# Two graph layers on 3,125 nodes and 100,000 edges: the node stages rebuilt on tiles of 128 consecutive nodes

### What is the reference?

```python
def layer(x, a, es, sh, src, dst):              # a: one number per node, sh: four per edge
    w  = silu(es @ fc1) @ fc2                   # 192 weights for each edge
    f0, f1 = x0 @ Wl_s * a, x1 @ Wl_v * a       # the table, 160 columns for each node
    sc = (x0 @ Wsc_s * a, x1 @ Wsc_v * a)       # the self part
    e0, e1 = f0[src], f1[src]                   # gathered, one row for each edge
    mid = products of w, e0, e1 and sh          # 4 x 96 columns for each edge
    s, v = segment_sum(mid, dst)                # s: 96, v: 3 x 96; layer 0 divides by the count
    alpha, out_s, out_v = s @ Wa * a, s @ W2_s * a, v @ W2_v * a
    return sc + alpha * out                     # layer 0
    # layer 1: cos(angle) * sc + sin(angle) * out, angle = 0.1 * alpha
x = layernorm(x + layer0(x))
x = layernorm(x + layer1(x))
```

### What was edited?

Tile i is now nodes 128 i to 128 i + 127, 25 tiles in 7 groups of four (the last has one), and the group with one tile comes first. TensorE takes its weights straight from `acc` (a column slice is contiguous now), DVE reads the products from PSUM, and `stage`, `Z`, `v_g`, `sq_g` and `xn_g` are gone. Mean and variance come from `bn_stats` and `bn_aggr` on DVE; ScalarE applies scale and offset. The input columns are split 128 + 32 instead of 64 + 96, with block-diagonal weights, and the table (F) and the self part (Y) are separate products: each is 128 columns and 32 columns for a tile. All F products come first, all Y products after them, in the head and in the middle. The products of the sums stay 66 and 3 x 32 columns for a tile in layer 0; in layer 1 they are 65 and 3 x 32, with 25 more products of one column that give all alphas at once, so that the angles are worked out once, on DVE, instead of five times on POOL. In layer 0 `acc` is cleared again group by group, not at once. The loops over node groups are unrolled. The edge loops are unchanged.

```diff
-NT = 25
-NP = N // NT
 P = 128
+NP = 128
+NT = -(-N // NP)
+NROWS = NT * NP
...
-GT = 5
-NG = NT // GT
+GT = 4
+NG = -(-NT // GT)
...
+LEAD = (2, 1)
+ZC = 256
+ORDER = (NG - 1, *range(NG - 1))
...
-        X = sb("X", [NP, NT, D])
-        FY = sb("FY", [NP, 2, NT, D])
-        Z = sb("Z", [NP, NT, 2 + D])
+        XY = sb("XY", [NP, NT, D])
+        FT = sb("FT", [NP, NT, D])
+        Y = sb("Y", [NP, NT, D])
+        x_a = sb("x_a", [P, NT * NP])
+        x_b = sb("x_b", [2 * V1, NG, 2, NP])
         acc = sb("acc", [CH, 4, NPAD])
-        xT = sb("xT", [VF, GT, 2, NP])
-        stage = sb("stage", [CH, GT, 4, NP])
-        v_g = sb("v_g", [NP, GT, D])
-        sq_g = sb("sq_g", [NP, GT, D])
-        xn_g = sb("xn_g", [NP, GT, D])
-        small = sb("small", [NP, 8, GT])
...
+        def sums_ps(l, j, k):
+            return PS[0:NP, 2 * (j % 2) + k // 2, (ZC - 6) * (k % 2):(ZC - 6) * (k % 2) + LEAD[l] + D]
+        def product_ps(pair, k):
+            return PS[0:NP, 2 * pair + k % 2, D * (k // 2):D * (k // 2) + D]
...
+                sp.dma_start(x_a[:, c], x_ta[:, c]).then_inc(s_xa[g], 16)
+            sp.dma_start(wts[0][:, 0:C_HEAD], wts0[:, 0:C_HEAD]).then_inc(s_whead, 16)
+            for g in range(3):
+                load_x_cols(g)
...
+            sp.dma_start(XY[:, :, :], x_v).then_inc(s_xld, 16)
+            sp.dma_start(wts[0][:, C_HEAD:C_END], wts0[:, C_HEAD:C_END]).then_inc(s_wts[0], 16)
...
+                    for j, g in enumerate(ORDER):
+                        t = tiles_of(g)
+                        end = NPAD if t[-1] == NT - 1 else NP * (t[-1] + 1)
+                        pool.wait_ge(s_conv, j + 1)
+                        pool.memset(acc[:, :, NP * t[0]:end], 0.0).then_inc(s_zero, 1)
+            for j, g in enumerate(ORDER):
+                t = tiles_of(g)
+                pool.wait_ge(s_self, j + 1)
+                rows = XY[:, t[0]:t[-1] + 1, :]
+                pool.tensor_tensor(rows, rows, Y[:, t[0]:t[-1] + 1, :], ALU.add).then_inc(s_xself, 1)
...
-                by_tile = acc[:, :, 0:N].rearrange("q c (p i) -> q c i p", i=NT)
-                act.activation(stage[:, :, :, :].rearrange("q k c p -> q c k p"), by_tile[:, :, ds(GT * g, GT), :],
-                               ACT.Copy).then_inc(s_stage, 1)
-            def conv_out(l, g):
-                for j, (k, n) in enumerate(BANKS):
-                    act.wait_ge(s_conv, 2 * (NG * l + g) + j + 1)
-                    act.activation(Z[:, ds(GT * g + k, n), :],
-                                   PS[0:NP, j, 0:n * ZC].rearrange("p (i f) -> p i f", f=ZC), ACT.Copy).then_inc(s_z, 1)
...
+            def moved(out_t, pair, k, i):
+                return act.activation(out_t[:, i, :], product_ps(pair, k), ACT.Copy, scale=a_sb[:, i:i + 1])
...
+            def normed(l, j):
+                act.wait_ge(s_inv, NG * l + j + 1)
+                for i in tiles_of(ORDER[j]):
+                    ins = act.activation(XY[:, i, :], XY[:, i, :], ACT.Identity, scale=inv_dev[:, i:i + 1],
+                                         bias=offset[:, i:i + 1])
+                ins.then_inc(s_x1, 1)
...
+            def table_1(j):
+                act.wait_ge(s_f1, j + 1)
+                for k, i in enumerate(tiles_of(ORDER[j])):
+                    ins = moved(FT, 3, k, i)
...
+            def columns_of(j):
+                g = ORDER[j]
+                t = tiles_of(g)
...
+                act.wait_ge(s_tr, j + 1)
+                act.activation(x_a[:, NP * t[0]:NP * (t[-1] + 1)], PS[:, 4, 0:NP * n], ACT.Copy)
+                r, c = V1 * min(n, 2), -(-n // 2)
+                act.activation(x_b[0:r, g, 0:c, :], PS[0:r, 5, 0:NP * c].rearrange("f (c n) -> f c n", n=NP),
+                               ACT.Copy).then_inc(s_xT, 1)
...
+            def between_layers():
+                for j in range(NG):
+                    deviation(0, j)
+                    if j > 0:
+                        table_1(j - 1)
+                    normed(0, j)
+                    columns_of(j)
+                table_1(NG - 1)
+                for j in range(NG):
+                    act.wait_ge(s_y1, j + 1)
+                    for k, i in list(enumerate(tiles_of(j)))[0::2]:
+                        ins = moved(Y, j % 3, k, i)
+                    ins.then_inc(s_y1a, 1)
...
+            def after_layers():
+                act.wait_ge(s_reduced, 1)
                 act.activation(sin_r, rest, ACT.Sin)
                 act.activation(sin_half, rest, ACT.Sin, scale=0.5).then_inc(s_sin, 1)
...
+                for j in range(3):
+                    self_scaled(j)
+                for j in range(NG):
+                    deviation(1, j)
+                    if j + 3 < NG:
+                        self_scaled(j + 3)
+                    normed(1, j)
...
+            act.wait_ge(s_const, 5)
+            act.activation(acc[:, 2:4, :].rearrange("q c n -> q (c n)"), zero_col[:, 0:1].broadcast_to([CH, 2 * NPAD]),
+                           ACT.Copy).then_inc(s_acc0, 1)
...
-                table_out_of_psum(0, g)
+            for g in range(NG):
+                act.wait_ge(s_f0, g + 1)
+                for k, i in list(enumerate(tiles_of(g)))[0::2]:
+                    ins = moved(FT, g % 3, k, i)
+                ins.then_inc(s_f0a, 1)
...
+            def scale_products(l):
+                for c, f in ((C_FA, 1.0 / 8), (C_YA, 1.0)):
+                    scaled(l, slice(0, P), c, c + S0, f / 8)
+                    scaled(l, slice(0, P), c + S0, c + P + 32, f / math.sqrt(32)).then_inc(s_wready, 1)
+            def scale_sums(l):
+                scaled(l, slice(S0, VF), C_S, C_S + 66, 1.0 / math.sqrt(3)).then_inc(s_wready, 1)
...
+            vec.wait_ge(s_xld, 16)
+            for g in range(NG):
+                vec.wait_ge(s_y0, g + 1)
+                for k, i in enumerate(tiles_of(g)):
+                    ins = vec.scalar_tensor_tensor(out=XY[:, i, :], in0=product_ps((NG + g) % 3, k), scalar=a_sb[:, i:i + 1],
+                                                   in1=XY[:, i, :], op0=ALU.mult, op1=ALU.add)
+                ins.then_inc(s_xy0, 1)
...
+            def node_group(l, j):
+                t = tiles_of(ORDER[j])
...
+                vec.wait_ge(s_conv, NG * l + j + 1)
...
+                    vec.wait_ge(s_xself, j + 1)
+                    factor = c_conv
+                for k, i in enumerate(t):
+                    ins = vec.scalar_tensor_tensor(out=XY[:, i, :], in0=sums_ps(l, j, k)[:, LEAD[l]:LEAD[l] + D],
+                                                   scalar=factor[:, i:i + 1], in1=XY[:, i, :],
+                                                   op0=ALU.mult, op1=ALU.add)
+                ins.then_inc(s_v, 1)
+                vec.wait_ge(s_v, NG * l + j + 1)
+                for i in t:
+                    ins = vec.bn_stats(stats[:, i, :], XY[:, i, :])
+                ins.then_inc(s_stats, 1)
+                vec.wait_ge(s_stats, NG * l + j + 1)
+                for i in t:
+                    ins = vec.bn_aggr(moments[:, i, :], stats[:, i, :])
+                ins.then_inc(s_mom, 1)
+                mean, square = [moments[:, c, o:o + 1].rearrange("p i o -> p (i o)") for o in range(2)]
+                vec.wait_ge(s_mom, NG * l + j + 1)
+                vec.tensor_scalar(var[:, c], square, 1e-5, None, ALU.add).then_inc(s_var, 1)
+                vec.wait_ge(s_var, NG * l + j + 1)
+                vec.wait_ge(s_sqrt, NG * l + j + 1)
+                vec.reciprocal(inv_a[:, c], dev[:, c]).then_inc(s_newton, 1)
+                vec.wait_ge(s_newton, n_c + 1)
+                vec.tensor_tensor(inv_b[:, c], inv_a[:, c], inv_a[:, c], ALU.mult).then_inc(s_newton, 1)
+                vec.wait_ge(s_newton, n_c + 2)
+                vec.tensor_tensor(inv_c[:, c], inv_b[:, c], var[:, c], ALU.mult).then_inc(s_newton, 1)
+                vec.wait_ge(s_newton, n_c + 3)
+                vec.tensor_scalar(inv_b[:, c], inv_c[:, c], -0.5, 1.5, ALU.mult, ALU.add).then_inc(s_newton, 1)
+                vec.wait_ge(s_newton, n_c + 4)
+                vec.tensor_tensor(inv_dev[:, c], inv_a[:, c], inv_b[:, c], ALU.mult).then_inc(s_newton, 1)
+                vec.wait_ge(s_newton, n_c + 5)
+                vec.scalar_tensor_tensor(out=offset[:, c], in0=mean, scalar=-1.0, in1=inv_dev[:, c],
+                                         op0=ALU.mult, op1=ALU.mult).then_inc(s_inv, 1)
+            def self_rows():
...
+                then(vec.tensor_tensor(angle, PS[0:NP, 7, 0:NT], a_ang[:, :], ALU.mult))
+                then(vec.tensor_scalar(rounded, angle, 1.0 / math.pi, ROUND, ALU.mult, ALU.add))
...
                 vec.sem_inc(s_agg, 1)
-                node_group(l, 0)
-                with vec.Fori(1, NG) as g:
-                    node_group(l, g)
+                if l == 1:
+                    angles()
+                for j in range(NG):
+                    node_group(l, j)
+                if l == 0:
...
+            def products(l, g, pair, ca, cb):
```

(222 more changed lines are left out.)

329 lines of the change are left out of this document (122 added, 207 removed).

### Where does the old version spend its time?

One profiled execution on the slowest core, in us unless ns is written; L12 is line 12 of the kernel. 1 busy time (PEld: TensorE's weight loads), 2 busy tenths in 40 slices (PEclk: granted clock), 3 DMA queues, 4 the chain that ended last, 5 costly groups with the idle time before them and its releaser, 6 DMA issues.

```text
span 2287.7 us, 57338 instructions
## 1 busy us (share of the span) xinstructions
PE 1963.7 (86%) x17116; PEld 1649.5 (72%) x17117; DVE 1684.6 (74%) x4367; ACT 1567.4 (69%) x5405; POOL 1533.3 (67%) x1689
## 2 busy tenths in 40 slices
PE   7599889998898998987768988989889898898863
PEld 4488777777777777776647877777777777777763
DVE  2498888888888888884337888888888888888724
ACT  3387777777777777775636777777777777777665
POOL 2677777777777777772027777777777777777712
PEclk9999999999999999997558999999999999999965
DMA  4333333333333333331013333333333333333301
GB/s 95 101 75 75 73 74 75 75 72 75 75 74 74 75 75 73 74 75 25 14 29 74 76 74 75 74 74 75 75 73 75 75 75 73 75 75 75 72 7 35
DMA packets 154571, 157.55 MB, mean 69 GB/s; under 512 B 89328, under 2 KB 126960, under 8 KB 154405
## 3 DMA queue, kind: packets, MB, share of 16 engines
q0 software_dynamic: 75264, 128.55, 23.2%
q1 hardware_dynamic: 79266, 28.47, 5.5%
HBM read 150.88 MB, written 6.00 MB: 69 GB/s over the span
## 4 chain that ended last, share of the span: by engine, by line
POOL 31%; issue 22%; PE 19%; DVE 11%; DMA 9%; ACT 5%; DVEq 2%; POOLq 1%; SPq 0%; ACTq 0%
POOL e_src L330 31%; DMA e_src<-ftab,idx 8%; PE PS L850 8%; PE PS L920 3%; PE PS L842 2%; PE PS L903 2%; PE PS L833 2%; DVE msg L715 2%; ACT stage L445 2%; PE PS L902 1%; DVE hot L617 1%; DVE t L688 1%; ACT e_sh L419 1%; PE PS L917 1%; DVE p L712 1%
## 5 line engine op out<-in xcount | busy, mean ns | idle before, releaser
L330 POOL DMA_INDIRECT e_src<-ftab,idx x1568 | 1483.1, 946 | 550.2 <-issue 468.8
L850 PEld LDWEIGHTS PS<-hot,msg 128*97 128x97 f32 x12544 | 1136.9, 169 | 300.4 <-issue 174.4
L850 PE MATMUL PS<-hot,msg 128*97 128x97 f32 x12544 | 1196.7, 254 | 157.3 <-ACT msg L426 82.1
L426 ACT ACTIVATE msg<-p,sh 128x64 f32<-128x64 f32 x3136 | 790.7, 335 | 412.4 <-DVE p L712 412.3
L419 ACT ACTIVATE e_sh<-e_src,sh 128x160 f32<-128x160 f32 x1568 | 539.6, 416 | 25.7 <-DMA e_src<-ftab,idx 20.4
L680 DVE TENSOR_TENSOR em<-e_src,PS 128x384 f32<-128x384 f32 x392 | 216.9, 553 | 307.3 <-DMA e_src<-ftab,idx 306.4
L842 PE MATMUL PS<-w_sb,hT 64*128 64x192 f32 x3136 | 369.4, 353 | 56.2 <-DVE hT L672 42.1
L842 PEld LDWEIGHTS PS<-w_sb,hT 64*128 64x128 f32 x3136 | 252.7, 188 | 101.7 <-DVE hT L672 58.1
L833 PE MATMUL PS<-es,w_sb 32*128 32x256 f32 x784 | 277.3, 433 | 7.4 <-DMA es<-es_t 7.4
L403 ACT ACTIVATE sig<-PS 128x256 f32<-128x256 f32 x392 | 144.8, 369 | 138.4 <-PE PS L833 138.3
L688 DVE TENSOR_REDUCE t<-em 128x128 f32<-128x384 f32 x392 | 229.5, 586 | 0.0
(11 more groups left out here) (113 smaller groups left out, 630.8 us busy)
## 6 DMA issues: line engine op xcount, KB each, us to landing
e_src<-ftab,idx POOLq DMA_INDIRECT x1568
es<-es_t SPq DMA_DIRECT2D x196, 64.0 KB
ftab<-FY SPq DMA_DIRECT2D x10, 390.6 KB
idx<-src_t SPq DMA_DIRECT2D x196, 4.0 KB
sh<-sh_t SPq DMA_DIRECT2D x196, 16.0 KB
X<-x_nodes SPq DMA_DIRECT2D x1, 1953.1 KB
nodes_out<-X SPq DMA_DIRECT2D x5, 390.6 KB
w_sb<-wts SPq DMA_DIRECT2D x2, 369.0 KB, 6.4
```

The costliest lines, as they stand in the source:

```text
L330: pool.indirect_dma_start(out=e_src[:, q, u, :], out_offset=None, in_=ftab, in_offset=bass.IndirectOffsetOnAxis(ap=idx[:, half, k:k + 1], ...
L426: ins = act.activation(msg[:, k, u, 1 + m, 0:S0], p1[:, k, u, :], ACT.Copy, scale=sh[:, half, k * U + u, 1 + m:2 + m])
L850: ins = pe.matmul(s_ps(k)[:, c, 0:width], msg[:, k, u, c, :], onehot[:, u, :], start=(u == 0), stop=(u == U - 1))
```

### How long did it take before?

| | before |
|---|---|
| time, median of three | 2288.7 us (2288.36 to 2289.5) |
| the profiled execution | 2289.55 us, span 2287.7 us |
| busy share PE / weight load / DVE / ACT / POOL | 86 / 72 / 74 / 69 / 67% |
| head: start to the first edge rows in `em` (L680) | 0 to 78.1 us |
| middle: last add to `acc` of layer 0 to the first `em` of layer 1 | 1060.4 to 1203.4 us |
| end: last add to `acc` of layer 1 to the end | 2189.7 to 2287.7 us |
| scaling of the first weights on DVE (L565), on the chain of the head | 8.95 us |
| transposes of six parts (L934), on the chain of the middle | 1.45 us |
| ScalarE table load | 1283 ns |

### What did the forecast say?

The prediction took the three node stages to decide, with the edge loops untouched: 31 us less in the end, 12 in the middle and 8 in the head, 51 us in all, giving 2237 us, range 2212 to 2258 us.

### Faster or slower?

Change in run time: -4.1%.

The changed kernel takes 2195.41 us (median of 4, 2194.07 to 2197.06) against 2288.53 us in the same comparison: 0.9594 of before, 95% interval 0.9577 to 0.961. That is 93 us faster, where 51 us were forecast, and outside the stated range of 2212 to 2258 us.

A forecast was written before the change was run, and what follows sets the result against it.

The forecast's parts named there:

- the node stages decide and the edge loops stay: Whole kernel: the edge loops are untouched, so the three node stages (head, middle, end) decide the change in time.
- the clock stays low: Middle and end: granted clock 0.51 and 0.52, the low level, although PE is busy; durations of that level were kept.
- The price of the table and self products: Middle: F and Y each cost 0.72 + 0.40 us for a tile, 2.24 us in all.
- Middle, 12 us forecast: Between the loops: Y ends 130 us after the last add, write and gathers hide behind it; about 12 us less.
- three exposed staging copies: Middle: three exposed staging copies go, as does the 9.0 us stall during the clearing of acc.
- Head, 8 us forecast: Head: F 28 us and Y 28 us replace 41; write and gathers hide behind Y, shorter weight scaling; about 8 us less.
- End, 31 us forecast: End: products take 52 us instead of 71, about 13 us are left afterwards instead of 27; 31 us less.
- DVE's work for a group fits under TensorE's: End: DVE's work per group fits under TensorE's 6.7 us.
- The other side, 2295 us: Slow case: Y's 28 us and DVE steps stalled by seven clearings all exposed in head and middle, end gaining only 20 us.

### Why the forecast of 2237 us was 42 us too high

**What made the kernel faster.** The three node stages gave the gain: 25.4 us in the head, 32.6 in the middle and 36.2 in the end. The main causes are that no staging copy stands before the products any more, some 40 us, and that the way from the last product to the first edge rows is hidden behind the self products, some 31 us. Three parts of the change were put back one by one in the changed kernel. (1) TensorE takes the sums straight from `acc`: with the strided staging copy put back in the end stage alone the kernel took 2222.9 us, 27.5 us more. In the middle the copies had stood on the chain of waits for 12.0 us before, twice whole and three times with 0.85 us. (2) All table products come first, so the table's way to DRAM and the first gathers run behind the self products: with the table held back until those were done it took 2214.9 us, 19.5 us more. From the last product to the first edge rows it was 23.6 us in the head and 15.0 us in the middle before, and is 4.9 and 2.8 us now. (3) The products for table and self part run in groups of one row height (the number of rows that a product reads): with the 128-row and the 32-row product of each tile interleaved the kernel took 2246.7 us, 51.3 us more, half of it in the head and half in the middle. That price is no share of the 93 us. The change doubled the number of these products, and they took 41 us in each of the two stages before and take 39 us now; the grouping is why twice as many cost no more, and it is what the forecast did not see. The chain of waits before, with the table's way in the head and the whole copies of the middle:

```profile
55.50 7.49 DMA ftab<-FY
...
68.00 9.99 DMA e_src<-ftab,idx
...
1062.08 4.74 ACT stage L445
...
1075.95 4.75 ACT stage L445
```

Two more parts are read from the traces only, and no run put them back: the 9.0 us of a stalled DVE step in the middle, and the stretch behind the last product of the end, 27 us before and 9.1 us after, where angles and table loads had stood.

**That the node stages decide and the edge loops stay: right.** The loops took 971.4 and 975.1 us before, 971.2 and 974.2 us after.

**That the clock stays low: right, but for some 4 us.** The granted clock is 0.51 in the middle in both kernels, and 0.52 and 0.53 in the end, mostly the 1.2 GHz level, though PE is busy 93 of 103 us and 51 of 52 us after. Only the first records behind each edge loop ran at half the duration (0.11 us apart instead of 0.21 us in the end), by estimate 2 us in each stage.

**The price of the table and self products, 1.12 us for a tile and table: wrong, and the step that failed.** It is the cost of the products that make table and self part. The forecast took the 0.72 us of a 128-column product before and 2 x 0.20 us for one of 32 columns, 2.24 us for both tables. Measured: eight records (four tiles) of 128 columns in 2.00 us and eight of 32 columns in 0.99 us, 0.75 us for a tile, 1.50 us for both tables. Over 25 tiles the forecast put 56 us into each stage; the chain of waits has 38.6 us in the head and 39.1 us in the middle. That is 17.4 and 16.9 us too much, 34 of the 42 us. The old figure was true only where it was read: before the change a 64-row product and a 96-row product alternated, 0.72 and 0.93 us. The runs show why. Reading 96 rows instead of 128 in the same order left 2.00 us and 2195 us unchanged, so 96 rows cost what 128 do. Interleaving products of 128 and 32 rows brought 0.72 us back for every tile. Interleaving two widths that both fill all rows cost only 10.9 us in all, and there the weight load was busy without a gap. So, after a switch of row height, the first weight load of a product is not covered by the product before it. In a run of one height only the first product pays: 0.72 us, then (2.00 - 0.72) / 3 = 0.43 us each.

The records of the weight load say the same. In the interleaved kernel the load after each switch, either way, starts 0.07 us before the end of the last record of the product before; in a run of equal 128-row products it starts 0.42 us before (the profile models these ends). The old kernel does it too, at both of its switches, between 64 and 96 rows that all start at row 0, and there the load stands idle before each first load (in brackets):

```profile
21.44 0.49 PEld L902 LDWEIGHTS PS<-w_sb,stage 64*125 64x125 f32 x2 [0.44 <-issue]
22.16 0.49 PEld L903 LDWEIGHTS PS<-w_sb,stage 96*125 96x125 f32 x2 [0.23 <-issue]
```

Not every change of height counts: the products of the sums alternate between 97 and 96 rows, and their loads follow each other 0.21 us apart without a gap. Which heights count as equal was not tried further.

The 32-row products gain in a second way: they stand on rows 0 to 31 and 32 to 63 in turn. With all of them on rows 0 to 31 eight records took 1.84 us instead of 0.99 us and the kernel 2217.1 us, 21.7 us more. On the same rows no record here came faster than its load of 128 columns, 0.20 to 0.21 us at the low clock; on two row groups it took 0.12 us.

The Trainium skill, page "TensorE: Matmul & The Clock Gate", section "LDWEIGHTS (loading the stationary operand)", says that a load's time follows its columns and not its rows; by that rule, the run with 96 rows agrees (2.00 us either way). The same page, section "The mechanism", lists that a weight load overlaps a running matmul only when the row group differs; its text above that list also names loads that target the background weight buffer. The run on one row group agrees with the list in direction (1.84 against 0.99 us). The run of equal 128-row products does not: eight loads of 0.21 us are 1.68 of its 2.00 us, which would leave 0.04 us for each of the eight records of 128 columns if none overlapped, and in the trace each of these loads starts 0.005 us after a matmul on the same rows has started. The measurement decides: loads on the same rows do overlap there. That would fit the background buffer, but no run here tests it.

**Middle, 12 us forecast, 32.6 us measured.** The last self product was put 130 us after the last add and came at 1138.3 - 1034.5 = 103.8 us. Of the 26 us, 16.9 are the price above and 6.1 the transposes, 12.6 us in all instead of 0.75 us for a tile; the sums took 41.2 us against 42. The pipeline ran as forecast, with the column copies (0.60 + 0.27 us for a group of four) laid bare seven times. Not all of it reached the edge loop: the first edge rows came 24.7 us earlier than forecast, and the first add 20.6 us, since 15.0 us lie between the two now and 11.0 us before. The forecast also counted three exposed staging copies; the chain before has two whole ones and the last 0.85 us of three more.

**Head, 8 us forecast, 25.4 us measured.** The direction and the way were right (write and gathers behind the self products, shorter scaling, 3.13 us instead of 8.95); the miss of 17 us is the price of the products, 17.4 us too high.

**End, 31 us forecast, 36.2 us measured: the steps were right, the sum somewhat low.** The forecast's own terms, 71 - 52 and 27 - 13 us, make 33 and not 31. Sums 42.7 us against 42; alphas (the 25 products of one column) 8.6 against 10, partly by the high clock at their start; the stretch behind the last product 9.1 against 13. The forecast that DVE's work for a group fits under TensorE's held: the chain stays on PE from the first alpha to the last product.

**The other side, 2295 us.** The forecast's slow case asked that all self products and seven stalled DVE steps be exposed. No DVE step stalled behind the seven short clearings: the step that had stood for 9.0 us behind one clearing took 0.16 us in each group.

### What carries over to other kernels?

Before a product's duration is carried over to a new layout, see what stood before it: a fp32 product of 128 columns after one of another row height (128 after 32, 64 after 96) cost 0.72 us here, the 128-row one in a run of equals 0.43 us, so group products by row height and place products of few rows on different row groups in turn. Small products of few moving columns are bound by their weight load (0.20 to 0.21 us for 128 columns at the low clock, whether 1 or 32 columns move), so their count is what costs. Lay tiles out so that the matmul can read its stationary operand in place, and issue first what a transfer or a gather waits for.

### What was not expected of the hardware?

- In the head the records show a granted clock of 1.00 (window 12 to 46 us), yet the products there take exactly what they take in the middle at 0.50: eight records of 128 columns 2.00 us in both. The durations fall only later, still under the same 1.00: the 32 records of the first set of edges (L867) took 4.86 us at 58 us, those of the next 2.92 us. The column alone doesn't say that the fast level is reached; compare the durations.
- TensorE busy without a gap did not bring the high clock back: it shows 0.50 from 2140 to 2180 us, with PE busy 40.00 of 40 us.
- A fp32 record cost no less for moving fewer columns: six records of 32 columns took 1.23 us, 0.20 us each, and in the kernel with the staging copy put back in the end the 50 records of one column took 10.16 us, 0.20 us each. Both load 128 columns of weights for every record.
- ScalarE's copy out of `acc` with a stride of 25 took 3.89 us for 2048 elements a partition, 1.9 ns each, while its clearing of 6464 contiguous elements took 5.59 us, 0.86 ns each. The clearing also reads one repeated column instead of `acc`, and the stride was not varied by itself.
- One clearing of 12928 elements a partition on GpSimd (10.9 us) held a DVE step of five elements for 9.0 us before; clearings of 1.8 us after it, beside steps of the same kind, held none. Which of length, operand or instant decides was not tried.
